# One half item in eight weighed by ScalarE between two turns on TensorE, and two softplus operations set around a scan

### What is the reference?

```python
def step(h, inp):                       # for each of the 4096 positions
    dl, ul, Bl, Cl = inp
    dA = jnp.exp(dl[..., None] * A)
    h = dA * h + (dl * ul)[..., None] * Bl[:, :, None, :]
    y = jnp.einsum('bkdn,bkn->bkd', h, Cl)
    return (h, y)
...
delta = jax.nn.softplus(dts + dt_projs_bias[None, :, :, None])
```

### Which lines change?

In each unit half item 5 is no longer multiplied on GpSimd. TensorE turns its two states, one after the other, into bank 7, the bank in which it also turns `dtu`. There the step lies along the partitions, and ScalarE copies each state out in four activations of a quarter tile, with C as a scale for each partition (`weigh_turned`, `hT`). `turn_y` turns these two tiles back in the same group as the summed `yT`. The first state is turned in half item 7, the second where the sums of half item 5 stood, in half item 0 of the next unit. C for these two states is loaded a second time in a small turned form (`load_cT`). The softplus logarithm goes to the tile that held its input, VectorE's first softplus operation moves ahead of the second scan of half item 3 (`bound_log`), and the product `dtu` moves on GpSimd from after half item 3 to after half item 4. The z weights load only the half that is used.

```diff
-POOL_DTU = 3
+POOL_DTU = 4
+TURNED = 5
+ACT_H0, ACT_H1 = 7, 0
...
+        hT = (regB[:, o:o + T], xd_odd[:, T:2 * T]); o += T
...
+            def weighed(c, d, g):
+
+                return unit(c, d) * (PAIRS - 1) + g + (g < TURNED)
...
+                    def load_cT(c, cp):
+                        k, n, _, _ = c
+                        rows = c_dram[l][k, place(k, n), 2 * TURNED * T:2 * (TURNED + 1) * T]
+                        sp.dma_start(cT[:, cp], rows.rearrange("(s q p) -> p s q", s=2, p=P),
+                                     allow_slow_non_contiguous=True).then_inc(cT_loaded, 16)
...
-                                sp.wait_ge(g_made, half(this, NDB - 1, 2 * h + 1) + 1)
+                                sp.wait_ge(g_made, weighed(this, NDB - 1, 2 * h + (2 * h + 1 != TURNED)))
                                 load_c(after, h)
+                            wait(sp, h_kept, 2 * NDB * S)
+                            load_cT(after, 1 - par)
...
                         pe.wait_ge(dtu_made, unit(c, d) + 1)
+
+                        wait(pe, h_kept, 2 * (unit(c, d) - 1))
...
-                        pe.wait_ge(g_made, J + 1)
+                        if g == TURNED:
+                            turn_h(c, d, 1, yT_mm)
+                            return
+                        pe.wait_ge(g_made, weighed(c, d, g))
...
+                    def turn_h(c, d, s, turned):
+
+                        pe.wait_ge(scanned, 2 * half(c, d, TURNED) + 2)
+
+                        wait(pe, dtT_made, min(unit(c, d) + 2, (LAST[3] + 1) * NDB))
+
+                        wait(pe, h_kept, 2 * unit(c, d) + s)
+                        for q in range(QS):
+                            at = slice(q * P, (q + 1) * P)
+                            mm = nc.tensor.matmul(ps[:, T_BANK, at], ring[:, TURNED % RING, s, at], ident[:],
+                                                  start=q == 0, stop=q == QS - 1, is_transpose=True)
+                        mm.then_inc(turned, 1)
...
                     def turn_y(c, d, up):
-                        for q in range(QS):
-                            at = slice(q * P, (q + 1) * P)
-                            mm = nc.tensor.matmul(ps[:, Y_BANK + up, at], yT[:, at], ident[:],
-                                                  start=False, stop=q == QS - 1, is_transpose=True)
+                        pe.wait_ge(h_kept, 2 * unit(c, d) + 2)
+                        for turned in (*hT, yT):
+                            for q in range(QS):
+                                at = slice(q * P, (q + 1) * P)
+                                mm = nc.tensor.matmul(ps[:, Y_BANK + up, at], turned[:, at], ident[:],
+                                                      start=False, stop=turned is yT and q == QS - 1,
+                                                      is_transpose=True)
                         mm.then_inc(y_mm, 1)
...
+                                if g == TURNED + 2:
+                                    turn_h(this, d, 0, h_mm)
...
-                        nc.scalar.activation(sp_t[:, 2], ps[:, Z_BANK, :], ACT.Ln,
+                        nc.scalar.activation(sp_t[:, 1], ps[:, Z_BANK, :], ACT.Ln,
...
+                    def weigh_turned(c, d, s, cp):
+
+                        U = unit(c, d)
+                        if s == 0:
+                            act.wait_ge(h_mm, U + 1)
+                        else:
+                            act.wait_ge(yT_mm, half(c, d, TURNED) + 1)
+                        if d == 0:
+                            act.wait_ge(cT_loaded, (c[3] + 1) * 16)
+                        if U == 0:
+                            act.wait_ge(odd_stored, odd_all(l))
+
+                        wait(act, y_mm, U)
+                        for q in range(QS):
+                            at = slice(q * P, (q + 1) * P)
+                            kept = nc.scalar.activation(hT[s][:, at], ps[:, T_BANK, at], ACT.Copy,
+                                                        scale=cT[:, cp, s, q:q + 1])
+                        kept.then_inc(h_kept, 1)
...
+                                if g == ACT_H0:
+                                    weigh_turned(this, d, 0, par)
+                                if g == ACT_H1 and (old := behind(this, before, d, 0, PAIRS)):
+                                    weigh_turned(old[0], old[1], 1, (par + (old[0] is not this)) % 2)
...
-                    def make_dt(c, d, up):
+                    def bound_log(c, d):
+
                         U = unit(c, d)
                         dve.wait_ge(sp_ln, U + 1)
-                        nc.vector.scalar_tensor_tensor(ps[:, Z_BANK, :], sp_t[:, 2], LN_SLACK, ps[:, Z_BANK, :],
+                        nc.vector.scalar_tensor_tensor(ps[:, Z_BANK, :], sp_t[:, 1], LN_SLACK, ps[:, Z_BANK, :],
                                                        ALU.add, ALU.min).then_inc(sp_half, 1)
+
+                    def make_dt(c, d, up):
+
+                        U = unit(c, d)
                         dve.wait_ge(sp_half, U + 1)
 
                         wait(dve, a_made, 2 * PAIRS * (U - 1))
                         nc.vector.tensor_tensor(dt[:, up, :], ps[:, Z_BANK, :], sp_t[:, 0],
                                                 ALU.add).then_inc(dt_made, 1)
...
+                        if g == (TURNED + RING) % PAIRS:
+
+                            wait(dve, carried, J - RING + 1)
...
+                            if nxt and s == 1 and g == DVE_DT:
+                                bound_log(*nxt)
...
+                                np_ = nxt and par_of(nxt[0], par, this, nxt[1])
+                                scans(this, d, g, nxt)
                                 if nxt and g == DVE_DT:
-                                    make_dt(*nxt, par_of(nxt[0], par, this, nxt[1]))
+                                    make_dt(*nxt, np_)
...
                     def weigh(c, d, g):
 
                         S = c[3]
+                        if g == TURNED:
+                            return
```

More of the change, by code:

```diff
@@ L62 @@
 V_ALL = V_TAP + NDB * TAPS
-B_SCAN = (2 * RING + 4 + 2 + 1 + 2 + 1 + 3 + 1) * T
+B_SCAN = (2 * RING + 4 + 2 + 1 + 2 + 1 + 2 + 1 + 1) * T
 B_STATS = NCB * NCH * 6
@@ L116, in build @@
         dts = regB[:, o:o + T]; o += T
-        sp_t = regB[:, o:o + 3 * T].rearrange("p (s t) -> p s t", s=3); o += 3 * T
+        sp_t = regB[:, o:o + 2 * T].rearrange("p (s t) -> p s t", s=2); o += 2 * T
         yT = regB[:, o:o + T]; o += T
+        hT = (regB[:, o:o + T], xd_odd[:, T:2 * T]); o += T
         decays = regB[:, o:o + 4 * T].rearrange("p (q s t) -> p q s t", q=2, s=2); o += 4 * T
@@ L122, in build @@
         carry = sb("carry", [P, NDB, NS])
-        z_w = xd_odd[0:CB, T:4 * T].rearrange("p (c e) -> p c e", c=NCB)
+        cT = sb("cT", [P, 2, 2, QS])
+        z_w = xd_odd[0:CB, 2 * T:2 * T + NCB * DI].rearrange("p (c e) -> p c e", c=NCB)
         o = 0
@@ L446, in first_dt @@
                         dve.wait_ge(in_mm, NCH)
-                        nc.vector.scalar_tensor_tensor(ps[:, FIRST_Z, :], sp_t[:, 2], LN_SLACK, ps[:, FIRST_Z, :],
+                        nc.vector.scalar_tensor_tensor(ps[:, FIRST_Z, :], sp_t[:, 1], LN_SLACK, ps[:, FIRST_Z, :],
                                                        ALU.add, ALU.min).then_inc(sp_half, 1)
@@ L534, in first_softplus @@
                         act.wait_ge(sp_exp, 1)
-                        nc.scalar.activation(sp_t[:, 2], ps[:, FIRST_Z, :], ACT.Ln, bias=1.0).then_inc(sp_ln, 1)
+                        nc.scalar.activation(sp_t[:, 1], ps[:, FIRST_Z, :], ACT.Ln, bias=1.0).then_inc(sp_ln, 1)
                     nc.scalar.preload_act_table_set("natural_log_exp_and_others")
@@ L680, in scan @@
              z_mm, sp_abs, sp_exp, sp_ln, sp_half, dt_made, dtu_made, tr_mm, dtT_made, diag_loaded,
-             a_made, b_made, scanned, carried, g_made, yT_mm, yT_kept, y_mm, y_kept, dw_loaded, col_made) = sems[:27]
+             a_made, b_made, scanned, carried, g_made, yT_mm, yT_kept, y_mm, y_kept, dw_loaded, col_made,
+             h_mm, h_kept, cT_loaded) = sems[:30]
             c_loaded = (c_q0, c_q1, c_q2, c_q3)
@@ L753, in _ @@
                         load_c(chunk_of(0, 0, 0), h)
+                    load_cT(chunk_of(0, 0, 0), 0)
                     wait_even(sp)
@@ L776, in step @@
                             sp.dma_start(xT[:, 0], x_half_of(l, b, 0)).then_inc(x_half0, 16)
-                            sp.dma_start(z_w, w_in[l]).then_inc(zw_loaded, 16)
+                            sp.dma_start(z_w, w_in[l][:, :, DI:]).then_inc(zw_loaded, 16)
                     chunks(sp, step)
@@ L997, in _ @@
                         keep_last(LAST, NDB - 1, g)
+                    weigh_turned(LAST, NDB - 1, 1, 1)
                     gather_y(LAST, NDB - 1)
@@ L1003, in _ @@
                 def _(dve):
+                    def bound_log(c, d):
+                        U = unit(c, d)
+                        dve.wait_ge(sp_ln, U + 1)
```

(14 more changed lines are left out.)

### Where does the old version spend its time?

How to read it: one execution, slowest core, us unless ns; L and a number is a source line. 1 busy time by engine, 2 the same in 40 slices (tenths; PEclk the granted TensorE clock), 3 DMA queues, 4 the chain that set the end, 5 groups by cost and what they waited for, 6 DMA issues and landing times. The chain is left out here.

```text
span 27883.3 us, 601976 instructions
## 1 busy us (share of the span) xinstructions
PE 26555.1 (95%) x242880; PEld 20096.8 (72%) x242880; DVE 25752.1 (92%) x24430; ACT 19516.8 (70%) x38384; POOL 23394.5 (84%) x10688
## 2 busy tenths in 40 slices
PE   9999999998999999999899999999989999999998
PEld 6776775775677677578567767767856776775785
DVE  8998998997899899899789989989978998998997
ACT  6776775775677677577567767757756776775775
POOL 7996995994799699599479969959947996995994
PEclk9999999999999999999999999999999999999999
DMA  3332333331333233333133323333313332332331
GB/s 108 106 102 83 108 106 85 108 111 45 104 108 102 83 107 106 85 108 111 45 106 106 102 85 106 107 85 108 109 48 105 105 105 84 105 108 85 109 110 47
DMA packets 3555690, 2679.60 MB, mean 96 GB/s; under 512 B 3255540, under 2 KB 3258828, under 8 KB 3294776
## 3 DMA queue, kind: packets, MB, share of 16 engines
q1 hardware_dynamic: 481016, 2618.60, 26.2%
q10 hardware_dynamic: 3071872, 22.20, 6.4%
HBM read 2541.99 MB, written 111.15 MB: 95 GB/s over the span
## 5 line engine op out<-in xcount | busy, mean ns | idle before, releaser
L1068 POOL TENSOR_TENSOR regB<-regB,regA 128x1024 f32<-128x1024 f32 x9216 | 21495.9, 2378 | 521.9 <-ACT carry L928 502.3
L1031 DVE TENSOR_TENSOR_SCAN regB<-regB,carry,ps 128x512 f32<-128x512 f32 x16128 | 19034.6, 1256 | 76.4 <-PE ps L816 69.5
L939 ACT ACTIVATE regB<-regB,a_neg 128x512 f32<-128x512 f32 x18432 | 12176.8, 709 | 1.2 <-issue 0.3
L816 PE MATMUL ps<-regA,regB 64*128 64x128 f32 x147456 | 10744.2, 285 | 106.2 <-DVE regB L1031 62.1
L816 PEld LDWEIGHTS ps<-regA,regB 64*128 64x128 f32 x147456 | 9006.6, 188 | 2397.8 <-issue 2139.7
L830 PE MATMUL ps<-ident,regB 128*128 128x128 f32 x73728 | 10074.4, 280 | 352.7 <-POOL regB L1068 216.2
L830 PEld LDWEIGHTS ps<-ident,regB 128*128 128x128 f32 x73728 | 7943.4, 141 | 2218.7 <-issue 776.0
L928 ACT ACTIVATE carry<-regB 128x2 f32<-128x2 f32 x9216 | 1886.1, 205 | 5517.1 <-DVE regB L1031 4959.5
L1031 DVE TENSOR_TENSOR_SCAN regB<-regB,ps 128x512 f32<-128x512 f32 x2304 | 2603.0, 1198 | 378.1 <-PE ps L816 318.0
L1058 POOL TENSOR_TENSOR regB<-regB,u 128x512 f32<-128x512 f32 x1140 | 1616.8, 1418 | 0.0
L396 POOL TENSOR_TENSOR regB<-regB,u 128x512 f32<-128x512 f32 x12 | 15.2, 1265 | 1684.2 <-DVE regB L450 1684.2
(11 more groups left out here) (115 smaller groups left out, 14527.9 us busy)
## 6 DMA issues: line engine op xcount, KB each, us to landing
regA<-c SPq DMA_DIRECT2D x1536, 1024.0 KB, 4.7
regA<-eye SPq DMA_DIRECT2D x384, 2048.0 KB, 7.6
regA<-x_in SPq DMA_DIRECT2D x16, 1536.0 KB, 11.6
x_keep<-regA SPq DMA_DIRECT2D x16, 1536.0 KB, 12.4
regA<-x_keep SPq DMA_DIRECT2D x16, 1536.0 KB, 10.9
regB<-xd SPq DMA_DIRECT2D x128, 192.0 KB
xd<-regB SPq DMA_DIRECT2D x64, 192.0 KB
x_out<-regA SPq DMA_DIRECT2D x8, 1536.0 KB
```

The costliest lines, as they stand in the source:

```text
L816: mm = nc.tensor.matmul(b.rearrange("p (t s) -> p s t", s=2), dtuT[at, up, q, :], diag[at, cp, q, g], start=True, stop=True)
L939: nc.scalar.activation(decays[:, g % 2, s], dt[:, up, :], ACT.Exp, scale=a_neg[:, c[0], d, 2 * g + s:2 * g + s + 1]).then_inc(a_made, 1)
L1031: nc.vector.tensor_tensor_scan(ring[:, g % RING, s, way], decays[:, g % 2, s, way], b[:, s, way], 0.0 if begun else carry[:, d, at:at + 1] ...
L1068: nc.gpsimd.tensor_tensor(ring[:, g % RING], ring[:, g % RING], c_all[:, g], ALU.mult).then_inc(g_made, 1)
```

### How long did it take before?

| what | value |
|---|---|
| median of 3 runs | 27,871.05 us (27,863.17 to 27,879.37) |
| span of the profiled execution | 27,883.3 us |
| TensorE busy | 26,555.1 us, 95% |
| VectorE busy | 25,752.1 us, 92% |
| GpSimd busy | 23,394.5 us, 84% |
| ScalarE busy | 19,516.8 us, 70% |
| L1068, products with C on GpSimd | 9,216, 21,495.9 us |
| L1031, scans on VectorE | 16,128 and 2,304, 19,034.6 and 2,603.0 us |
| L816, inputs on TensorE | 147,456 matmuls, 10,744.2 us |
| L830, transposes that sum | 73,728 matmuls, 10,074.4 us |
| L1007, L1012, the softplus pair on VectorE | 1,140 each, 767.7 and 788.5 us |

### What happened to the run time?

Slower: a run takes 8.4% more time than it did.

The changed kernel takes 30,222.6 us (30,218.40 to 30,234.65, 4 runs) against 27,868.1 us before: 1.0843 times as long, 95% interval 1.0829 to 1.0858. The forecast was 28,950 us.

The account below looks back on a forecast made before the run. VectorE, GpSimd and TensorE were taken as full, with TensorE paying: +0.76 us plus 0.1 to 0.5 us of waits, times 1,152 units, adds 990 to 1,450 us. Forecast 28,950 us, range 28,450 to 29,450 us.

Parts of the forecast that it names:

- In a unit GpSimd loses one product of 2.37 us: GpSimd, scan stages: each unit has one product of 2.37 us less; no other change to GpSimd was counted.
- TensorE is what pays: TensorE, turn_y: 4 transposes become 12; the added 1.02 us less 0.26 us idle gives +0.76 us a unit.
- 0.1 to 0.5 us a unit of new waits from uneven work and from copies between two turns: TensorE, light in half items 0 to 3, heavy in 4 to 7, with ScalarE copying between turns: an estimated addition.
- VectorE saves 0.1 us: VectorE, softplus: parting its second operation from the next scan saves some 0.1 us a unit.
- The other side: TensorE's steps, only paced by partners, close up; VectorE alone sets the time, about 27,750 us; chance of faster 0.08.
- The side: Whole kernel: chances of slower 0.88, faster 0.08, within 0.2% 0.04.

### Why the prediction had the side right and the size wrong

**The main cause.** The change moves `dtu`, the product that feeds the next unit, on GpSimd from behind the product of half item 3 (product 3) to behind product 4. On TensorE the transposes of `dtu` stand ahead of the inputs of half item 7, so the scans of half item 7 wait for `dtu`, `dtu` for product 4, and product 4 for the scans of half item 4: a ring of 15.8 us on VectorE up to the carry of 4, 2.65 us for keeping it and for product 4, 1.4 for `dtu`, 0.55 for its transposes and 1.2 for the inputs, 21.6 us a unit where it took 20.1. With this move alone in the kernel before, the time rose by 10.5%, a part of it through a lower TensorE clock; with the move undone in the changed kernel, it was 1.9% over before instead of 8.4%; with the move kept in the kernel before and the transposes of `dtu` put behind the inputs of half item 7, it was 2.1%. So the order of the steps makes most of the loss; everything else in the change makes the rest, some 1.9%.

In the changed kernel a second ring is as long along rows, to about 0.1 us: ScalarE keeps the carry of half item 7 late, and GpSimd's six products from 7 to 4 then run in a row up to `dtu`. Keeping the carries of 6 and 7 ahead of ScalarE's weighed copies opened 0.48 us of idle ahead of product 4 and gave only 0.1 us a unit, 8.4% to 7.8%. Both rings run through the late `dtu`; whether putting its transposes behind the inputs of half item 7 would cut both in the changed kernel was not run.

**"In a unit GpSimd loses one product of 2.37 us" and nothing else of it.** This is the step that failed. The prediction took GpSimd's part to be one product less, and did not follow the move of `dtu` at all. The trace before had the number:

```profile
1532.63 1.27 POOL L1058 TENSOR_TENSOR regB<-regB,u 128x512 f32<-128x512 f32 x1
...
1534.97 0.60 PE L798 MATMUL ps<-ident,regB 128*128 128x128 f32 x4
```

`dtu` ended at 1533.90 and TensorE came to its transposes at 1534.97, 1.07 us later. A product of 2.33 us put ahead of it cannot fit in 1.07 us. Leaving out product 5 does not help, as it stands behind `dtu`: the saved product turned into idle time, 197 us of 1,000 ahead of GpSimd's products.

**"TensorE is what pays", +0.76 us a unit.** This step put the price of eight added transposes, 1.02 us, less TensorE's idle time. The mechanism is real and was mis-sized. Eight more transposes alone in the kernel before cost 1.5%, 411 us, 0.36 us a unit. The changed kernel with `dtu` put back runs at 20.6 us a unit, as does the kernel before with the eight transposes, and TensorE is busy in 500 and 499 of 500 us. If TensorE is the limit there, it needs 20.6 - 1.02 = 19.6 us before and had some 0.6 us of slack, an estimate. I took its idle time, 0.26 us a unit, for all of it, but matmuls count as busy to a modelled end past the next possible start: in the kernel before the same group of 16 matmuls was followed by the next group after 1.09 us at 1515.45 and after 1.13 us at 1517.65, the same eight transposes after 1.02 us at 1522.05 and after 1.11 us at 1516.54, and no row of the matmuls shows the difference as idle:

```profile
1515.45 1.16 PE L816 MATMUL ps<-regA,regB 64*128 64x128 f32 x16
...
1516.54 1.09 PE L830 MATMUL ps<-ident,regB 128*128 128x128 f32 x8
...
1517.65 1.16 PE L816 MATMUL ps<-regA,regB 64*128 64x128 f32 x16
...
1518.78 1.09 PE L830 MATMUL ps<-ident,regB 128*128 128x128 f32 x8
```

The Trainium skill, Perfetto Trace Analysis, section Identifying the Most-Contended Engine, says that the busy share of matmuls is not a good measure of how close a kernel is to its roofline, the limit that the engine sets; with TensorE busy for 98.7% (493.6 of 500 us) in the kernel before and about 3% to spare, the trace agrees.

**0.1 to 0.5 us a unit of new waits from uneven work and from copies between two turns.** It came at its lowest bound or not at all. The changed kernel with `dtu` put back took 28,535.5 us and the kernel before with eight added transposes 28,418.6 on the same chip: 117 us, or 0.1 us a unit, for ScalarE's copies, the uneven work and the added small loads together. The term looked for new waits in the wrong place, and the sum lacked its largest one.

**VectorE saves 0.1 us.** About right and without effect: the two softplus operations now hold it for 0.58 us each, 1.16 us together against 1.32, while it waits 1 to 1.8 us for the inputs of half item 7.

**The other side**, TensorE's steps only paced by its partners and closing up, was wrong: eight transposes alone did cost time, 1.5%.

**The side.** "Slower" came out right, and partly by luck: the mechanism that was forecast is worth 1.5 to 1.9%, and the rest of the 8.4% came from a step that the prediction did not look at.

**Directions along columns** take 22.3 us a unit, 0.7 more. There `dtu` reads its input with a stride, and VectorE waits for the logarithm (timeline of the changed kernel):

```profile
904.28 0.69 DVE L1073 SCALAR_TENSOR_TENSOR ps<-regB,ps 128x512 f32<-128x512 f32 x1 [0.27 <-ACT regB L944]
...
904.62 0.21 ACT L969 ACTIVATE carry<-regB 128x2 f32<-128x2 f32 x1
...
904.91 7.02 POOL L1146 TENSOR_TENSOR regB<-regB,regA 128x1024 f32<-128x1024 f32 x3 [0.44 <-ACT carry L969]
...
909.14 0.20 ACT L969 ACTIVATE carry<-regB 128x2 f32<-128x2 f32 x1 [1.51 <-DVE regB L1106]
...
911.87 1.53 POOL L1134 TENSOR_TENSOR regB<-regB,u 128x512 f32<-128x512 f32 x1
```

`dtu` takes 0.25 us more and the wait for the logarithm is 0.27. The remaining 0.2 is GpSimd's: it waits for the carry of half item 2 (904.62) and then does products 2, 3 and 4 in a row, so that product 4 begins some 0.2 us after the carry of 4 (909.14 for 0.20 us) was kept. The mean over both kinds rose from 20.18 to 22.10 us (16,000 us of 793 and of 724 decays), and 1.92 us times 1,152 units is some 2,210 of the 2,354 us measured.

**How I got there.** My first ring ran through GpSimd, the weighed copies and the carries that ScalarE keeps behind them. It forecast rightly that undoing the move would help, and wrongly that keeping these carries first would bring most of the loss back (8.4% and 7.8% were left) and that the move alone would be nearly free (it cost 10.5%). It was a real ring of nearly the same length as the one that held the time without it.

### What carries over to other kernels?

When a change moves one step behind another in an engine's program, take from the trace how long its consumer would still have let it wait, and compare that with the step put ahead of it; do so for steps that are mentioned only in passing. A pipeline of in-order engines has rings: follow one from a step back to the same step a unit later and add up the starts, since such a ring can set the time with no engine full. When an experiment shifts idle time from one place of an engine to another and the time stands still, the ring has not been cut, or a second one of nearly the same length stands behind it; ask of every step of a ring what else it would have had to wait for, and how much sooner that was there.

### What did the hardware show?

Less work on TensorE can make a kernel slower. With the eight transposes of the turn back left out, its idle time ahead of the transposes of `dtu` grew to 2.32 us in a unit along columns, the granted clock in the 3 us that followed was 0.53 (full is 2.4 GHz, the lower level 1.2), and 16 matmuls took 2.08 us instead of 1.16. The mean clock of the run was 0.945 against 0.977, and the kernel took 31,193 us, 11.4% over before, where the changed kernel took 8.4%. The move of `dtu` alone in the kernel before did the same: clock 0.944, units of 21.7 us beside others of 23.2 to 23.5. So part of the price of a ring is paid through the clock, and the added transposes of the change lessened it. The Trainium skill, TensorE: Matmul & The Clock Gate, section Part 1: The HAM clock gate, says that the clock follows how busy TensorE has recently been; these runs agree.
